# Four leading token tiles side by side in the K/V projection of a retention and expert layer on eight cores

## What was changed

The first four tiles are computed together in `first_tiles`: for each quarter of the weights, TensorE runs that quarter of tiles 0, 1, 2 and 3, each tile with a K and a V bank of its own (K in 0, 1, 4, 5, V in 2, 3, 6, 7). The state takes banks 4 to 7, so it begins only when tiles 2 and 3 have left them; the backlog is worked off two tiles' states at a time from tile 5 on. xw gets eight buffers (four of them in the space of v_tm), krw four. VectorE makes the decayed V of tile 2 only after the K of tile 3. In the load queue xw0 to xw3 come right behind wkv0, wkv1 to wkv3 follow, then xw4 to xw7. SyncE's tables wait for xw3 and come in another order. The loads of xT are issued from tile 6 on, one for every two tiles, where they were issued from tile 2 on, one for every three.

```diff
--- before.py
+++ after.py
@@ -136,14 +136,14 @@
     wkv = [at(f"wkv{i}", 8 * K * i, 4096) for i in range(4)]
     k_tm = at("k_tm", 32 * K, 8192)
     v_tm = at("v_tm", 48 * K, 8192)
-    xw = [at(f"xw{i}", (128 + 4 * i) * K, 2048) for i in range(4)]
+    xw = [at(f"xw{i}", (128 + 4 * i if i < 4 else 32 + 4 * i) * K, 2048) for i in range(8)]
     cwt = at("cwt_sb", 144 * K, 1024, F32)
     swt = at("swt_sb", 148 * K, 1024, F32)
     cot = at("cot_sb", 152 * K, 1024, F32)
     sot = at("sot_sb", 156 * K, 1024, F32)
     kvf = at("kvf", 168 * K, 2048, F32)
     vdr = [at(f"vdr{i}", (176 + 4 * i) * K, 2048) for i in range(2)]
-    krw = [at(f"krw{i}", (184 + i) * K, 512) for i in range(2)]
+    krw = [at(f"krw{i}", (184 + i if i < 2 else 158 + i) * K, 512) for i in range(4)]
     vwr = [at(f"vwr{i}", (186 + i) * K, 512) for i in range(2)]
     t1 = [at(f"t1_{i}", (188 + 2 * i) * K, 512, F32) for i in range(2)]
     t2 = [at(f"t2_{i}", (192 + 2 * i) * K, 512, F32) for i in range(2)]
@@ -238,7 +238,7 @@
     s_own = sem("s_own")
     s_rtr = sem("s_rtr")
     s_wkv = [sem(f"s_wkv{i}") for i in range(4)]
-    s_xw = [sem(f"s_xw{i}") for i in range(4)]
+    s_xw = [sem(f"s_xw{i}") for i in range(8)]
     s_xo = [sem(f"s_xo{i}") for i in range(4)]
     s_wq = [sem(f"s_wq{i}") for i in range(8)]
     s_sof = sem("s_sof")
@@ -318,6 +318,10 @@
     def ap(t, width, off, dims):
         return bass.AP(t, off, [[width, 128]] + dims)
 
+    def k_bank(i):
+
+        return (0, 1, 4, 5)[i] if i < 4 else i % 2
+
     def nupd(n):
 
         return (n // 16) * 15 + n % 16
@@ -340,23 +344,40 @@
 
 
     def pe_prog(t):
+        def first_tiles():
+
+            for c in range(4):
+                t.wait_ge(s_wkv[c], 16)
+                for i in range(4):
+                    if c == 0:
+                        t.wait_ge(s_xw[i], 16)
+                    kb = k_bank(i)
+                    for dc in range(4 * c, 4 * c + 4):
+                        x = xw[i][:, dc * 128:(dc + 1) * 128]
+                        w0 = (dc % 4) * 1024
+                        t.matmul(pb[kb][:, :], x, wkv[c][:, w0:w0 + 512],
+                                 start=dc == 0, stop=dc == 15)
+                        m = t.matmul(pb[kb + 2][:, :], x, wkv[c][:, w0 + 512:w0 + 1024],
+                                     start=dc == 0, stop=dc == 15)
+                    if c == 3:
+                        m.then_inc(pe_kv, 1)
+
         def kv_tile(i):
             if i < 16:
-                t.wait_ge(s_xw[i % 4], 16 * (i // 4 + 1))
+                t.wait_ge(s_xw[i % 8], 16 * (i // 8 + 1))
             else:
                 t.wait_ge(s_xo[(i - 16) // 4], 16)
-            if i >= 2:
-                t.wait_ge(dv_k, 3 * (i - 1))
-                t.wait_ge(ac_v, i - 1)
+
+            prev = i - 4 if i < 6 else i - 2
+            t.wait_ge(dv_k, 3 * (prev + 1))
+            t.wait_ge(ac_v, prev + 1)
             for dc in range(16):
                 if i < 16:
-                    x = xw[i % 4][:, dc * 128:(dc + 1) * 128]
+                    x = xw[i % 8][:, dc * 128:(dc + 1) * 128]
                 else:
                     o = dc * 512 + ((i - 16) % 4) * 128
                     x = xT[(i - 16) // 4][:, o:o + 128]
                 w0 = (dc % 4) * 1024
-                if i == 0 and dc % 4 == 0:
-                    t.wait_ge(s_wkv[dc // 4], 16)
                 t.matmul(pb[i % 2][:, :], x, wkv[dc // 4][:, w0:w0 + 512],
                          start=dc == 0, stop=dc == 15)
                 m = t.matmul(pb[2 + i % 2][:, :], x, wkv[dc // 4][:, w0 + 512:w0 + 1024],
@@ -366,16 +387,22 @@
         def state(i):
             t.wait_ge(dv_kr, i + 1)
             t.wait_ge(dv_vd, 4 * (i + 1))
+            if i == 0:
+                t.wait_ge(dv_k, 12)
+                t.wait_ge(ac_v, 4)
             for g in range(4):
-                m = t.matmul(pb[4 + g][:, :], krw[i % 2][:, g * 128:(g + 1) * 128],
+                m = t.matmul(pb[4 + g][:, :], krw[i % 4][:, g * 128:(g + 1) * 128],
                              vdr[i % 2][:, g * 512:(g + 1) * 512],
                              start=i == 0, stop=i == 15)
             m.then_inc(pe_st, 1)
 
-        for i in range(32):
+        first_tiles()
+        done = 0
+        for i in range(4, 32):
             kv_tile(i)
-            if 1 <= i <= 16:
-                state(i - 1)
+            while i >= 5 and done < min(16, 2 * (i - 4), i):
+                state(done)
+                done += 1
 
 
         t.wait_ge(s_cst, CST)
@@ -660,11 +687,22 @@
         v.memset(wB[:, :], 0.0)
         v.memset(cB[:, :], 0.0).then_inc(dv_srt, 1)
         v.wait_ge(s_cst, CST)
+        def vdecay(i):
+
+            if i >= 2:
+                v.wait_ge(pe_st, i - 1)
+            v.wait_ge(ac_v, i + 1)
+            for g in range(4):
+                v.tensor_tensor(ap(vdr[i % 2], 2048, g * 512, [[128, 4], [1, 128]]),
+                                ap(vwr[i % 2], 512, g * 128, [[0, 4], [1, 128]]),
+                                ap(vdw, 256, i * 16 + 4 * g, [[1, 4], [0, 128]]),
+                                ALU.mult).then_inc(dv_vd, 1)
+
         for i in range(32):
             w = i < 16
             ti = i % 16
             cs, sn = (cwt, swt) if w else (cot, sot)
-            kb = pb[i % 2]
+            kb = pb[k_bank(i)]
             r = i % 2
             if i == 16:
                 v.wait_ge(s_own, 32)
@@ -681,15 +719,14 @@
                             ap(sn, 1024, ti * 64, [[0, 4], [1, 64]]), ALU.mult).then_inc(dv_k, 1)
             v.wait_ge(dv_k, 3 * (i + 1))
             if w:
-                if i >= 2:
-                    v.wait_ge(pe_st, i - 1)
-                v.tensor_tensor(krw[r][:, :], t1[r][:, :], t2[r][:, :], ALU.add).then_inc(dv_kr, 1)
-                v.wait_ge(ac_v, i + 1)
-                for g in range(4):
-                    v.tensor_tensor(ap(vdr[r], 2048, g * 512, [[128, 4], [1, 128]]),
-                                    ap(vwr[r], 512, g * 128, [[0, 4], [1, 128]]),
-                                    ap(vdw, 256, ti * 16 + 4 * g, [[1, 4], [0, 128]]),
-                                    ALU.mult).then_inc(dv_vd, 1)
+                if i >= 4:
+                    v.wait_ge(pe_st, i - 3)
+                v.tensor_tensor(krw[i % 4][:, :], t1[r][:, :], t2[r][:, :], ALU.add).then_inc(dv_kr, 1)
+
+                if i == 3:
+                    vdecay(2)
+                if i != 2:
+                    vdecay(i)
             else:
                 v.tensor_tensor(k_tm[:, ti * 512:(ti + 1) * 512], t1[r][:, :], t2[r][:, :],
                                 ALU.add).then_inc(dv_kr, 1)
@@ -944,7 +981,7 @@
             if i < 16:
                 if i >= 2:
                     a.wait_ge(dv_vd, 4 * (i - 1))
-                a.copy(vwr[i % 2][:, :], pb[2 + i % 2][:, :]).then_inc(ac_v, 1)
+                a.copy(vwr[i % 2][:, :], pb[2 + k_bank(i)][:, :]).then_inc(ac_v, 1)
             else:
                 a.copy(v_tm[:, (i - 16) * 512:(i - 15) * 512], pb[2 + i % 2][:, :]).then_inc(ac_v, 1)
             if i == 16:
@@ -1077,17 +1114,19 @@
 
     def pool_prog(g):
         g.dma_start(wkv[0][:, :], wkv_d.ap()[0, :, :]).then_inc(s_wkv[0], 16)
-        g.dma_start(xw[0][:, :], xw_d.ap()[0, :, :]).then_inc(s_xw[0], 16)
+        for i in range(4):
+            g.dma_start(xw[i][:, :], xw_d.ap()[i, :, :]).then_inc(s_xw[i], 16)
         for i in range(1, 4):
             g.dma_start(wkv[i][:, :], wkv_d.ap()[i, :, :]).then_inc(s_wkv[i], 16)
-        for i in range(1, 4):
+        for i in range(4, 8):
             g.dma_start(xw[i][:, :], xw_d.ap()[i, :, :]).then_inc(s_xw[i], 16)
         g.dma_start(rtr[:, :], rt_d.ap()).then_inc(s_rtr, 16)
-        for i in range(4, 16):
-            g.wait_ge(pe_kv, i - 3)
-            g.dma_start(xw[i % 4][:, :], xw_d.ap()[i, :, :]).then_inc(s_xw[i % 4], 16)
-            if i % 3 == 2:
-                b = i // 3 - 1
+        for i in range(8, 16):
+            g.wait_ge(pe_kv, i - 7)
+            g.dma_start(xw[i % 8][:, :], xw_d.ap()[i, :, :]).then_inc(s_xw[i % 8], 16)
+            if i % 2 == 1:
+                b = i // 2 - 4
+                g.wait_ge(pe_kv, i - 3)
                 g.dma_start(xT[b][:, :], xo_d.ap()[b, :, :]).then_inc(s_xo[b], 16)
         g.wait_ge(pe_kv, 16)
         for h in range(4):
@@ -1209,13 +1248,15 @@
 
 
     def sp_prog(y):
-        for dst, src in ((ident, id_d), (ltri, lt_d), (ones, on_d), (cst, cst_d), (kdec, kdec_d),
-                         (vdw, vdw_d), (cwt, cwt_d), (swt, swt_d)):
+        y.wait_ge(s_xw[3], 16)
+        for dst, src in ((cwt, cwt_d), (swt, swt_d), (vdw, vdw_d), (ident, id_d), (ltri, lt_d),
+                         (ones, on_d), (cst, cst_d), (kdec, kdec_d)):
             y.dma_start(dst[:, :], src.ap()).then_inc(s_cst, 16)
         y.wait_ge(dv_k, 12)
         y.dma_start(cot[:, :], cot_d.ap()).then_inc(s_own, 16)
         y.dma_start(sot[:, :], sot_d.ap()).then_inc(s_own, 16)
         y.wait_ge(dv_k, 48)
```

(1 more changed line is left out.)

## What the kernel has to compute

```python
x = L0_attn_x                                          # [4, 4096, 2048] float32
x = layernorm(x + attention(x))                        # linear attention with decay, 16 query heads, 4 K/V heads
x = layernorm(x + ffn(x))                              # shared expert + top-1 of 8 experts

def attention(x):                                      # both in chunks of 64 tokens
    q, k, v = x @ wq.T, x @ wk.T, x @ wv.T             # 2048 -> 16*128, 4*128, 4*128
    q, k = rope(q), rope(k)                            # by token position
    for each chunk, for each query head h (k, v of head h // 4):
        scores = (q @ k.T) * diag[h]                   # decay exp(-lam_h * distance), causal
        o      = scores @ v + (q * q_dec[h]) @ kv[h]
        kv[h]  = blk[h] * kv[h] + (k * k_dec[h]).T @ v # the state, 128 x 128 for each head
    return o @ wo.T

def ffn(x):
    logits = x @ router_w;  e = argmax(logits);  s = sigmoid(max(logits))
    xs = x * s
    out = (silu(xs @ gate_w[e]) * (xs @ up_w[e])) @ down_w[e]
    return out + (silu(x @ shared_gate_w) * (x @ shared_up_w)) @ shared_down_w
```

## Where the time went without the edit

| what | value |
|---|---|
| three timed runs | 3269.32, 3276.96, 3073.04 us (median 3269.32) |
| the profiled execution's own time, and its span | 3069.69 us; 3068.1 us on the slowest of eight cores (3056.4 to 3068.1) |
| TensorE busy over the span | 2662.4 us (87%) |
| VectorE, ScalarE, GpSimd busy | 715.2, 529.8, 428.1 us |
| DMA | 421.79 MB, mean 137 GB/s |
| 0 to 10 us: TensorE busy, DMA share, GB/s | 0.00 us, 0.71, 92 |
| 10 to 20 us | 2.25 us, 1.03, 162 |
| 20 to 30 us | 4.89 us, 1.02, 178 |
| 30 to 40 us | 5.15 us, 1.00, 204 |
| 40 to 60 us | 18.78 us, 0.83, 135 |
| 60 to 80 us and each stretch of 20 us up to 160 | 20.00 us, DMA share 0.99 to 1.04, then 0.19 |
| the four L360/L362 loads of weights / sixteen of xw | 1024 KB each / 512 KB each |
| tables on SyncE's queue at the start | cwt and swt 512 KB each, cst and vdw 128 KB each, three of 32 KB, one of 8 KB |

### One profiled run, no edit

One profiled execution on the slowest core, in us unless ns is written; L12 is line 12 of the kernel. 1 busy time (PEld: TensorE's weight loads), 2 busy tenths in 40 slices (PEclk: granted clock), 3 DMA queues, 4 the chain that ended last, 5 costly groups with the idle time before them and its releaser, 6 DMA issues.

```text
span 3068.1 us, 53382 instructions; the slowest of 8 cores (3056.4 to 3068.1 us)
## 1 busy us (share of the span) xinstructions
PE 2662.4 (87%) x16814; PEld 1577.4 (51%) x16814; DVE 715.2 (23%) x1472; ACT 529.8 (17%) x899; POOL 428.1 (14%) x644
## 2 busy tenths in 40 slices
PE   6999989789999999999999999999746666675998
PEld 2444444345444444456666677676534444454443
DVE  2534666534431111100000000000000000000555
ACT  0012444424420000001111111111000000000111
POOL 1001444300000101021111212111111111100000
PEclk9999999899999999999999999999977878787999
DMA  9822221755543344499999999999998777767553
GB/s 155 152 56 45 61 61 30 135 166 175 169 103 76 85 94 92 88 158 175 173 173 174 173 173 175 173 172 172 236 161 139 138 134 140 135 129 171 175 182 124
DMA packets 150190, 421.79 MB, mean 137 GB/s; under 512 B 15168, under 2 KB 68800, under 8 KB 142912
## 3 DMA queue, kind: packets, MB, share of 16 engines
q0 software_dynamic: 74304, 284.75, 55.8%
q1 hardware_dynamic: 75648, 133.63, 14.1%
HBM read 608.90 MB, written 73.70 MB: 222 GB/s over the span
## 4 chain that ended last, share of the span: by engine, by line
PE 68%; DMA 21%; DVE 3%; issue 3%; POOL 2%; ACT 2%; another core or an unknown queue 1%; SPq 0%; DVEq 0%; ACTq 0%; POOLq 0%
PE pb L590 25%; PE pb L514 14%; DMA ch<-eg 11%; DMA y_s<-yst 8%; PE pb L456 7%; PE pb L645 7%; PE pb L412 4%; PE pb L360 4%; PE pb L362 4%; DMA xw<-xw 1%; DMA hT<-he_s 1%; POOL vd L1106 1%; POOL qh_b L1128 1%; DVE hb L917 1%; PE pbh L529 1%
## 5 line engine op out<-in xcount | busy, mean ns | idle before, releaser
L590 PE MATMUL pb<-ch,xsT 128*128 x5888 | 785.6, 276 | 56.0 <-DVE hb L917 36.5
L590 PEld LDWEIGHTS pb<-ch,xsT 128*128 128x128 bf16 x5888 | 572.1, 98 | 252.9 <-issue 110.2
L590 PE MATMUL pb<-ch,hT 128*128 x2944 | 392.5, 285 | 225.3 <-ACT yst L1064 175.0
L590 PEld LDWEIGHTS pb<-ch,hT 128*128 128x128 bf16 x2944 | 296.6, 101 | 320.6 <-issue 251.0
L514 PE MATMUL pb<-x1T,sgw 128*128 128x512 bf16 x2048 | 450.3, 379 | 0.7 <-DVE pre L770 0.7
L514 PEld LDWEIGHTS pb<-x1T,sgw 128*128 128x128 bf16 x2048 | 198.2, 98 | 230.3 <-issue 0.7
L917 DVE TENSOR_TENSOR hb<-sge,pb 128x256 bf16<-128x256 f32 x192 | 67.2, 406 | 788.4 <-ACT sge L1050 787.9
L456 PE MATMUL pb<-wo,o_t 128*128 128x512 bf16 x1024 | 230.7, 382 | 16.1 <-DMA o_t<-o_s 16.1
L1192 POOL DMA_DIRECT2D ch<-eg x256 | 135.7, 532 | 724.2 <-PE pb L590 641.3
L412 PE MATMUL pb<-xT,wq 128*128 128x512 bf16 x1024 | 230.8, 379 | 0.0
L645 PE MATMUL pb<-dw,hsb 128*128 128x512 bf16 x960 | 207.4, 379 | 0.0
(11 more groups left out here) (137 smaller groups left out, 1923.3 us busy)
## 6 DMA issues: line engine op xcount, KB each, us to landing
ch<-eg POOLq DMA_DIRECT2D x256, 512.0 KB, 36.3
ch<-ed POOLq DMA_DIRECT2D x128, 512.0 KB, 24.8
xres<-xt SPq DMA_DIRECT2D x16, 1024.0 KB, 8.1
out<-outb SPq DMA_DIRECT2D x16, 1024.0 KB, 5.5
y_s<-yst SPq DMA_DIRECT2D x88, 128.0 KB, 4.5
he_s<-hst SPq DMA_DIRECT2D x75, 128.0 KB, 9.6
hT<-he_s SPq DMA_DIRECT2D x5, 1920.0 KB, 23.6
xw<-xw POOLq DMA_DIRECT2D x16, 512.0 KB, 15.3
```

What stands on the lines that cost most here:

```text
L590: m = t.matmul(pb[i // 2][:, o:o + 256], lhs(w, k), ch[c % 24][:, bass.ds(vs[i], 256)], start=k == 0 and i % 2 == 0, stop=k == 15, skip_gr ...
```

## A guess before measuring

The prediction took loads to bound the first stage up to 42.93 us, then TensorE. A gain of 14.7 us less 9 us of VectorE stalls gave 3069.7 - 5.7 = 3064 us, range 3054 to 3074 us.

## On the chip

Run time went up by 0.59%.

The changed kernel is slower, by a little: the ratio to the kernel before is 1.0059, with a 95% interval of 1.0039 to 1.0079, that is about 18 us. The lowest times are 3089.56 us after and 3072.57 us before. The profiled execution took 3091.97 us, where before it took 3069.69 us. I had forecast 3064 us.

A forecast was written before the change was run, and what follows sets the result against it.

The forecast's parts named there:

- The step that failed: First stage, loads: weights, xw0 to xw3 and tables must land before tile 3 is whole; last weight quarter at about 43 us.
- The backlog: First stage, behind tile 5: VectorE's order leaves TensorE idle about 6 us ahead of tile 6, 3 us ahead of tile 7.
- The gain of the four tiles: First stage: four tiles end at about 51 us, with two states 52.7 us instead of 67.44 us, gaining about 14.7 us.
- later stages were to inherit: Stages behind the first: none is tied to an absolute time, so all inherit the net gain of 5.7 us.
- The forecast's strongest way to the other side: First stage: half clock costs 7 us more, stalls ahead of tiles 6 to 9 reach 14 us; about 3076 us, no chance given.

## Review

### Why the prediction was wrong

The forecast was 5.7 us faster; the kernel is about 18 us slower. The main cause of the measured outcome is VectorE's late start: the tables were issued at 25.3 to 29.3 us instead of 1.1 to 6.1 us, the last of eight landed at 66.6 us, VectorE waits for all eight before its first tile, and TensorE stood 12.78 us ahead of tile 4, whose K bank VectorE had not read. With that wait cut to the three tables that are read, and nothing else changed, the Q projection (the next stage) began 14.8 us earlier and the ratio to the kernel before was 1.0014 instead of 1.0059. A second hold-up, the order of VectorE's work on the first tiles, is nearly as large: with it cured alone the Q projection began 13.6 us earlier. The forecast had priced that one at 9 us and the first at nothing.

- **The step that failed** is the one that took the tables only as bytes: weights, tokens and tables "must land before tile 3 is whole", about 43 us. It never asked when VectorE could begin. The rows had the answer half way: before, VectorE's first instruction was released by the last table at 43.41 us, when tile 0 had been whole since 41.71 us, so it had no time to spare; the diff puts a wait of 24 us in front of the tables' loads and leaves the semaphore's count at eight. The new order, with cwt, swt and vdw in front, can't help as long as one count covers them all: they had landed by 51.5 us, and VectorE waited 15 us more for kdec. In the kernel before, holding the tables back until the second quarter of the weights had landed, and nothing else, moved the Q projection by 13.1 us, with a ratio of 1.0035 (1.0023 to 1.0048).
- **The backlog was foreseen, and its price was too low**: states 0 and 1 come only behind tile 5, VectorE's decayed V of tiles 2 and 3 waits for them, and K of tile 4 stands behind that. The prediction had 6 and 3 us of waits ahead of tiles 6 and 7, and they are 5.73 and 3.32 us. It left out what TensorE loses behind such waits. Its matmuls came back at 0.43 us each, the 1.2 GHz level, for about 4.5 us after the waits of 12.78 and 5.73 us, and in tile 7 too, 0.4 us after it had begun at full speed behind 3.32 us: 6.1 us in all, 4.0 us of it behind the two waits of the backlog. With VectorE's order changed alone (K of tiles 4 and 5 read ahead of the waiting decays) the Q projection began 13.6 us earlier, not 9. The Trainium skill ("TensorE: Matmul & The Clock Gate", "Loop structure matters more than you think") warns that a long wait for a load between matmuls leaves them running at half the clock. The trace agrees, here with waits for VectorE: the one of 5.73 us cost 2.3 us more in the tile behind it.
- **The gain of the four tiles was mis-sized**: side by side they were to end at about 51 us, for a gain of 14.7 us. They ended at 55.64 us, and the gain is 8.0 us on that core, 8.7 us in the mean of the eight. I took 42.93 us, where tile 1's tokens landed, for the end of all the loads; xw2 and xw3 came behind it (the slowest of the early token loads took 43.7 us from issues at 4.4 to 5.4 us, so it ended at 48 us or later). The last quarter of the weights, now the last of the same eight loads, was there at 48.57 us.
- **Holding the tables back did help the loads**: with the tables issued at once the four tiles ended at 58.9 us in the mean of the cores, 3 us later.
- **The rest held**: later stages were to inherit what the first one wins or loses, and the shift of the first stage went through to the end almost unchanged, 18.5 us at the start of the Q projection and 17.4 us in the mean span. With both hold-ups removed the change gives 9.0 us at that point and a ratio of 0.9972 (0.9958 to 0.9985). So the 24.2 us between the forecast (5.7 us earlier) and the start of the Q projection (18.5 us later) are nearly made up of 14.8 us for the late start, 13.6 - 9 = 4.6 us for the backlog and 14.7 - 9.0 = 5.7 us for the smaller gain, 25.1 us in all.

The forecast's strongest way to the other side named the clock and the stalls, 3076 us, and not the tables. Why kdec, the last of 1.4 MB in its queue, needed 37.4 us for its 8 KB is shown by the queues: from 49 to 67 us the tokens' queue moved 877 packets with 2.68 MB and the tables' queue 733 packets with 0.25 MB.

### What to carry to other kernels

When a diff delays a small load, follow its semaphore to every engine that waits on it, and to the highest count: a wait for all of a group is a wait for its last member, read or not. In a stage that begins limited by loads, find the moment at which each consumer can first run, not only when the bytes of the largest loads are there. And once a change lets several tiles finish together, the engine that empties the banks and the order of its work set when the matmuls go on; behind each wait of 3.3 to 17.7 us on TensorE slow matmuls cost 1.7 to 3.0 us more in these traces.

### What the runs showed of the hardware

- A transfer's time depended on what was queued beside it: kdec (8 KB, the last of 1.4 MB in its queue) took 37.4 us from issue to landing in the changed kernel and 19.2 us when four token loads were held back. Beside another queue the tables got 212 packets through from 41 to 49 us; when that queue ran dry in the same stretch they got 931.
- TensorE's clock fell after it was already running again: behind a wait of 3.32 us two matmuls followed at 0.22 us and the next ones at 0.43 us, for about 3.5 us (106.80 to 110.42 us).
- One line that delays 1.4 MB of tables moved the Q projection of the old kernel by very different amounts from core to core, 280.0 to 293.1 us, where the starts lay within 4 us before. It follows the landing of the last table: VectorE began at 51.99 us on one core and 65.52 us on another, and on each the Q projection came 227.5 to 228.6 us later. Why the landings differ so much stays open.
